# A graph layer's sums in four PSUM banks, with two output chunks begun together

**Trace summary.** The page is one execution under the profiler, slowest core; times in us unless marked ns, Lnnn a source line. Parts: engine busy times, 40 slices in busy tenths (PEclk is TensorE's granted clock), DMA queues, the critical chain, the costliest instruction groups (busy, mean ns, idle before and its releaser), DMA issues.

```text
span 1144.7 us, 20344 instructions
## 1 busy us (share of the span) xinstructions
PE 1125.9 (98%) x6055; PEld 940.5 (82%) x6055; DVE 851.8 (74%) x1502; ACT 667.7 (58%) x1369; POOL 402.1 (35%) x534
## 2 busy tenths in 40 slices
PE   9999999999999999999999999999999999999997
PEld 5677888888888888888888888888889788898786
DVE  8988788888777777778777777777888135187665
ACT  2676666666766666676767666666744223241362
POOL 2005475566565545555655545452000000002000
PEclk9999999999999999999999999999999999999999
DMA  8743622322222222222222222221101102022101
GB/s 250 297 153 140 204 83 70 91 70 90 71 86 74 89 71 85 75 78 82 74 87 69 89 71 88 72 86 43 38 1 64 48 12 98 0 93 74 37 1 46
DMA packets 28313, 95.91 MB, mean 84 GB/s; under 512 B 7109, under 2 KB 7359, under 8 KB 24178
## 3 DMA queue, kind: packets, MB, share of 16 engines
q0 software_dynamic: 18592, 54.42, 15.9%
q1 hardware_dynamic: 9552, 40.85, 10.2%
q10 hardware_dynamic: 130, 0.13, 0.0%
HBM read 86.52 MB, written 8.85 MB: 83 GB/s over the span
## 4 chain that ended last, share of the span: by engine, by line
PE 89%; DVE 5%; ACT 3%; DMA 1%; issue 1%; POOL 0%; SPq 0%; DVEq 0%; ACTq 0%; POOLq 0%
PE ps L1071 13%; PE ps L1073 13%; PE ps L1072 13%; PE ps L1064 10%; PE ps L1065 10%; PE ps L1066 10%; PE ps L1079 3%; PE ps L1169 3%; PE ps L1078 3%; PE ps L1168 3%; PE ps L1173 1%; PE ps L1197 1%; PE ps L1108 1%; DVE ended L1696 1%; PE ps L1122 1%; PE ps L1123 1%
## 5 line engine op out<-in xcount | busy, mean ns | idle before, releaser
L1071 PE MATMUL ps<-we_hi,s_hi 128*128 128x512 f32 x664 | 268.3, 404 | 0.3
L1073 PE MATMUL ps<-we_hi,s_lo 128*128 128x512 f32 x664 | 260.0, 392 | 0.0
L1072 PE MATMUL ps<-we_lo,s_hi 128*128 128x512 f32 x664 | 259.7, 391 | 0.0
L636 POOL DMA_INDIRECT xg<-h_dram,node_picks x166 | 175.9, 1060 | 96.7 <-POOL node_picks L626 66.3
L770 ACT ACTIVATE m_hi<-msg 128x512 fp32r<-128x512 f32 x166 | 105.0, 632 | 161.7 <-DVE msg L1810 161.7
L630 POOL DMA_INDIRECT rbf<-in_edge,edge_picks x162 | 166.1, 1025 | 49.3 <-issue 39.0
L1815 DVE TENSOR_TENSOR m_lo<-msg,m_hi 128x512 fp32r<-128x512 f32 x166 | 114.9, 692 | 56.1 <-ACT m_hi L770 55.9
L1073 PEld LDWEIGHTS ps<-we_hi,s_lo 128*128 128x128 f32 x664 | 124.6, 188 | 28.4
L1803 DVE TENSOR_TENSOR s_lo<-s,s_hi 128x1024 fp32r<-128x1024 f32 x83 | 101.7, 1226 | 60.7 <-ACT s_hi L764 60.7
L1071 PEld LDWEIGHTS ps<-we_hi,s_hi 128*128 128x128 f32 x664 | 125.0, 188 | 21.9 <-issue 0.6
L1072 PEld LDWEIGHTS ps<-we_lo,s_hi 128*128 128x128 f32 x664 | 125.4, 189 | 21.0
(11 more groups left out here) (323 smaller groups left out, 2422.8 us busy)
## 6 DMA issues: line engine op xcount, KB each, us to landing
fold_dram<-folded SPq DMA_DIRECT2D x6, 1024.0 KB, 8.9
wstage<-fold_dram SPq DMA_DIRECT2D x6, 1024.0 KB, 4.7
stage<-in_fold_a SPq DMA_DIRECT2D x3, 1024.0 KB, 16.8
stage<-in_fold_b SPq DMA_DIRECT2D x3, 1024.0 KB, 23.7
w_raw<-in_nodew SPq DMA_DIRECT2D x3, 1024.0 KB, 9.4
wstage<-in_selfw SPq DMA_DIRECT2D x3, 1024.0 KB, 5.1
xg<-h_dram,node_picks POOLq DMA_INDIRECT x166, 3.4
rbf<-in_edge,edge_picks POOLq DMA_INDIRECT x162, 2.8
```

The costliest lines, as they stand in the source:

```text
L636: pool.indirect_dma_start(xg[t.slot][:, j], None, h_dram, bass.IndirectOffsetOnAxis(ap=node_picks[t.slot][:, j:j + 1], axis=0)).then_inc(x ...
L1071: pe.matmul(outp, lh, rh, start=False, stop=False, skip_group_check=True)
L1072: pe.matmul(outp, lh, rl, start=False, stop=False, skip_group_check=True)
L1073: return pe.matmul(outp, ll, rh, start=False, stop=False, skip_group_check=True)
```

**Old kernel.**

| | before |
|---|---|
| median of 3 executions (lowest to highest) | 1144.94 us (1143.65 to 1146.83) |
| span of the profiled execution | 1144.7 us |
| PE busy | 1125.9 us (98%) |
| DVE busy | 851.8 us (74%) |
| ACT busy | 667.7 us (58%) |
| POOL busy | 402.1 us (35%) |
| share of PE in the chain that ended last | 89% |

**Reference program.**

```python
def _mean_agg(h, src, dst, n):
    s = jax.ops.segment_sum(h[src], dst, num_segments=n)
    deg = jax.ops.segment_sum(jnp.ones((src.shape[0],), h.dtype), dst, num_segments=n)
    return s / jnp.maximum(deg, 1.0)[:, None]

h = jax.nn.relu(feat @ W_init.T)
for l in range(3):
    h_self = h
    fwd_neigh = _mean_agg(h, src, dst, n) @ W_fwd[l].T
    bwd_neigh = _mean_agg(h, dst, src, n) @ W_bwd[l].T
    cat = jnp.concatenate((h_self, fwd_neigh, bwd_neigh), axis=1)
    h = jax.nn.relu(cat @ W_self[l].T)
```

**Modification.** The 16 sums of a layer rotate through 4 banks instead of 8, and a table gives the banks of the layer's other units. TensorE computes the self part (m = 0) of output chunks 0 and 1, then the rest of chunk 0, then the rest of chunk 1. VectorE makes the low part of the first weight before the first `scale` (it was after the third), of the second weight after the seventh (it was after the eleventh); ScalarE makes the second weight's high part ahead of sum 5 (it was sum 8). The low part of the counts, `adj_lo[0]`, is made by GpSimd once the high part is there, instead of by VectorE in the stage before the layers.

```diff
@@ -129,13 +129,32 @@
 
 
 H1_AT, MID2_AT, MID3_AT = places("h1", H1, "degrees"), places("mid2", MID, "product"), places("mid3", MID, None)
+SUM_UNITS, SUM_BANKS = 16, 4
+WOVEN_BANK = {("out", 0): 4, ("out", 1): 5, ("turn", 0): 6, ("out", 2): 7, ("turn", 1): 2, ("out", 3): 0, ("turn", 2): 1,
+              ("out", 4): 3, ("turn", 3): 4, ("turn", 4): 6}
+LAYER_BANKS = {i: i % SUM_BANKS for i in range(SUM_UNITS)}
+LAYER_BANKS.update({SUM_UNITS + at: WOVEN_BANK[what, c] for what, c, at in WOVEN})
+
+
 def layer_bank(n):
 
-    return (n if n < 16 else n + 1) % 8
+    return LAYER_BANKS[n]
+
+
+def last_bank(n):
+
+    return n % SUM_BANKS if n < SUM_UNITS else (n - 12) % 8
+
+
+def former_in_layer(n, last):
+
+    banks = {i: last_bank(i) for i in range(SUMROW + 2)} if last else LAYER_BANKS
+    mine = [i for i in banks if i < n and banks[i] == banks[n]]
+    return max(mine) if mine else max(i for i in LAYER_BANKS if LAYER_BANKS[i] == banks[n]) - LAYER_UNITS
 
 
 BANK = {u: u % 8 for u in range(UNIT["layer0"])}
-BANK.update({u: layer_bank(u - UNIT["layer2"]) for u in range(UNIT["layer2"], UNIT["lin_b"])})
+BANK.update({u: last_bank(u - UNIT["layer2"]) for u in range(UNIT["layer2"], UNIT["lin_b"])})
 BANK.update({UNIT["conv_a"] + i: b for i, b in enumerate((5, 6, 7, 4))})
 BANK.update({UNIT["last"] + c: c for c in range(C)})
 _rest = [UNIT["lin_b"] + c for c in range(C)] + [UNIT["conv_b"], UNIT["conv_b"] + 1]
@@ -147,7 +166,7 @@
     if BANK[_u] in _held:
         FORMER[_u] = _held[BANK[_u]]
     _held[BANK[_u]] = _u
-WEIGHT_TIMES = (0, 8)
+WEIGHT_TIMES = (0, 5)
 NC_BYTES = C * F * 4
 EPS = 1e-5
 
@@ -691,6 +710,8 @@
                     pool.tensor_tensor(adj_lo[0][:, c, d], diag[:, 1, c], adj_hi[0][:, c, d],
                                        op=ALU.subtract).then_inc(adj_self, 1)
 
+            pool.wait_ge(adj_whole, 1)
+            pool.tensor_tensor(adj_lo[0][:], acc3, adj_hi[0][:], op=ALU.subtract).then_inc(adj_split, 1)
             pool.wait_ge(w_split, 2 * 3 * LAYERS)
             add_loops()
 
@@ -954,6 +975,7 @@
                     return
                 out_and_turned(lambda n: count(16 + n), lambda n: ps[:, layer_bank(16 + n)])
 
+            act.wait_ge(adj_split, 1)
             with act.Fori(0, LAYERS - 1) as l:
                 layer(l, False)
             layer(LAYERS - 1, True)
@@ -1348,7 +1370,7 @@
                 mm.then_inc(filled, 2)
 
             def out_and_turn(made, unit_of, out_chunk):
-                for what, c, at in WOVEN:
+                for what, c, at in WOVEN[2:]:
                     if what == "out":
                         out_chunk(c, unit_of(at)).then_inc(filled, 1)
                         continue
@@ -1359,17 +1381,19 @@
                 def count(n):
                     return l * LAYER_UNITS + (UNIT["layer0"] + n)
 
+                bank_of = last_bank if last else layer_bank
+
                 def layer_unit(n):
 
-                    pe.wait_ge(freed, count(n - 6 if 16 <= n < 23 else n - 7))
-                    return ps[:, layer_bank(n)]
+                    pe.wait_ge(freed, count(former_in_layer(n, last) + 1))
+                    return ps[:, bank_of(n)]
 
                 pe.wait_ge(freed, count(OUT_AT[C - 2] + 1 - WOVEN_UNITS))
 
                 def sums(i, chunks):
                     d, f = i // 8, i % 8 // 2
                     cols, w = halves(i)
-                    b = layer_unit(i) if 0 in chunks else ps[:, layer_bank(i)]
+                    b = layer_unit(i) if 0 in chunks else ps[:, bank_of(i)]
                     fs = slice(f * P, f * P + P)
                     for c in chunks:
                         mm = by_adj(b[:, 0:w], (h_hi[:, c, fs], h_lo[:, c, fs]),
@@ -1379,16 +1403,16 @@
 
                 for i in range(2):
                     sums(i, range(C - 1))
-                turn_back(C - 1, ps[:, 6], l * C + C)
+                turn_back(C - 1, ps[:, WOVEN_BANK["turn", C - 1]], l * C + C)
                 pe.wait_ge(freed, count(OUT_END - WOVEN_UNITS))
                 for i in range(2):
                     sums(i, (C - 1,))
                 for i in range(2, 16):
                     sums(i, range(C))
 
-                def out_chunk(c, b):
+                def out_chunk(c, b, parts=range(3)):
                     n = slice(c * NC, c * NC + NC)
-                    for m in range(3):
+                    for m in parts:
                         if c == 0:
                             pe.wait_ge(w_split, l * 6 + 2 * (m + 1))
                         if c == 0 and m:
@@ -1400,8 +1424,14 @@
                                        m == 0 and k == 0, m == 2 and k == K - 1)
                     return mm
 
+                first_banks = [layer_unit(16 + c) for c in range(2)]
+                for c in range(2):
+                    out_chunk(c, first_banks[c], range(1))
+                for c in range(2):
+                    out_chunk(c, first_banks[c], range(1, 3)).then_inc(filled, 1)
+
                 if last:
-                    for c in range(C - 1):
+                    for c in range(2, C - 1):
                         out_chunk(c, layer_unit(16 + c)).then_inc(filled, 1)
                     pe.wait_ge(adj_self, 3 * C + 1)
                     for i in range(2):
@@ -2028,9 +2058,6 @@
                     if c == 0:
                         coefs(1, C - 1)
                 elif what == "degrees":
-                    if c == 0:
-                        dve.wait_ge(adj_whole, 1)
-                        dve.tensor_tensor(adj_lo[0][:], acc3, adj_hi[0][:], op=ALU.subtract).then_inc(adj_split, 1)
                     degree_rows(c, u)
                 elif what == "lin":
                     dve.wait_ge(act_done, done)
@@ -2078,7 +2105,7 @@
                         dve.wait_ge(freed, count(0))
                     else:
                         dve.wait_ge(z_lo_ready, l * 16 + i - 1)
-                    dve.tensor_tensor(z32[:, i % 2, 0:w], ps[:, i % 8, 0:w], rdeg[d][:, cols], op=ALU.mult).then_inc(freed, 1)
+                    dve.tensor_tensor(z32[:, i % 2, 0:w], ps[:, i % SUM_BANKS, 0:w], rdeg[d][:, cols], op=ALU.mult).then_inc(freed, 1)
 
                 def low(i):
                     cols, w = halves(i)
@@ -2092,12 +2119,13 @@
                     dve.tensor_tensor(w_lo[slot][:].rearrange("p k f -> p (k f)"), wstage[:],
                                       w_hi[slot][:].rearrange("p k f -> p (k f)"), op=ALU.subtract).then_inc(w_split, 1)
 
+                weight_low(0)
                 scale(0)
                 for i in range(1, 16):
                     scale(i)
                     low(i - 1)
-                    if i - 2 in WEIGHT_TIMES:
-                        weight_low(WEIGHT_TIMES.index(i - 2))
+                    if i - 1 == WEIGHT_TIMES[1]:
+                        weight_low(1)
                 low(15)
                 weight_low(2)
                 if last:
@@ -2116,7 +2144,7 @@
                         if c == 1:
                             dve.wait_ge(w_split, 2 * 3 * LAYERS + 1)
                             dve.tensor_tensor(lin2_lo[:], wstage[:], lin2_hi[:], op=ALU.subtract).then_inc(w_split, 1)
-                        node_out(count(16 + c), ps[0:NC, layer_bank(16 + c)], c)
+                        node_out(count(16 + c), ps[0:NC, last_bank(16 + c)], c)
                     return
                 out_and_turned(lambda n: count(16 + n), lambda n: ps[:, layer_bank(16 + n)], lambda n: acts(16 + n))
 
@@ -2128,6 +2156,7 @@
                 moments(2, c)
                 coefs(2, c)
 
+            dve.wait_ge(adj_split, 1)
             with dve.Fori(0, LAYERS - 1) as l:
                 layer(l, False)
             layer(LAYERS - 1, True)
```

**Estimate beforehand.** The prediction took TensorE to set the pace inside the three graph layers. First layer +1.2 us and the other two +3.2 us made +4.4 us, hence 1149.3 us, range 1145.0 to 1153.0 us.

**Outcome.** New time over old: 1.0106, so slower.

| | before | after |
|---|---|---|
| median (lowest to highest), 4 executions each | 1145.82 us (1143.65 to 1146.83) | 1158.86 us (1157.16 to 1159.10) |
| span of the profiled execution | 1144.7 us | 1157.3 us |
| ratio after / before, 95% interval | | 1.0106 [1.0087, 1.0125] |

What follows compares the result with a forecast made beforehand.

Steps and rivals of the forecast that it cites:

- The layers' term: Three graph layers: first layer 4.9 - 3.7 = +1.2 us, other two together +3.2 us, in all +4.4 us.
- The term for the side-by-side start: First layer: starting two output chunks side by side removes the wait for the third weight's low part, -3.7 us.
- The clock term: First layer: behind the fifth sum's 3.3 us late start, TensorE's lower clock costs again some 1.6 us.
- The strongest way to the other side: Ahead of the layers: moving the subtraction removes TensorE's 1.7 us wait; with no lower clock (-1.6), ends near 1146.0 us.

**Why the prediction was wrong.**

The prediction was 1149.3 us, in a range of 1145.0 to 1153.0 us, 4.4 us slower; measured were 1158.86 us, 13.0 us slower. The direction held and the size did not.

**The step that failed** was that moving the counts' subtraction from VectorE to GpSimd is free: that it only leaves VectorE ahead of the layers, where it held no path. It is the main cause of the loss, some 7 of the 13.0 us. GpSimd's subtraction lasts 6.94 us, against 3.41 us on VectorE, and starts in the middle of the first node MLP, the stage ahead of the layers, as soon as the counts' high part exists. A subtraction of VectorE with both inputs in SBUF that begins meanwhile lasts 6.44 us instead of 0.49 us and ends 0.35 us after GpSimd's; VectorE's low parts, the banks that they free and TensorE's next stage follow late, and TensorE's granted clock averages 0.72 instead of 1.00 in the 12 us behind. With only this subtraction moved in the kernel before, the time rose by 7.4 us, ratio 1.0067 [1.0050, 1.0084]; with it moved back in the changed kernel the loss fell from 13.0 to 5.0 us. Cut into five GpSimd instructions, with the same work, it held VectorE's subtractions for about 0.6 us each and the loss was 7.7 us instead of 13.0. Each held subtraction ended 0.34 us behind a piece. So the hold lasts until the GpSimd instruction ends. The changed kernel's trace loses 8.1 us ahead of the layers, and about 1.5 us of this are not GpSimd's: TensorE's granted clock was 0.79 over 8 us before GpSimd began, and 1.00 in the trace of the kernel before. So 6.6 us are left to the hold there. The prediction checked whether anyone waits for the result and not what runs beside the instruction.

The Trainium skill states this in "SBUF — State Buffer": by its section "Who interferes with whom", a VectorE instruction with two SBUF inputs contends with a GpSimd instruction that reads SBUF, and by its section "SBUF: two separate sides" the one that starts first has the shared ports for the whole instruction while the other fully blocks. The trace agrees, with 6.44 us against 0.49 us. By "Who interferes with whom" in the same page of the Trainium skill, `tensor_reduce` does not contend on this chip; here, too, the trace agrees, for VectorE's reductions took 0.79 us beside GpSimd's five pieces and 0.80 us without.

**The layers' term** was forecast as +4.4 us. It came out as 3.8 us in the changed kernel's trace. With the subtraction back on VectorE the time was 5.0 us longer than before, by the ratio's interval 3.0 to 6.8 us, and the layers 5.9 us longer in that kernel's trace. The waits at the fifth sum were forecast as 3.3, 1.9 and 1.9 us and were 3.13, 1.74 and 1.74 us. The mechanism is shown by taking it apart: four banks with the weight splits at their old places made the kernel 3.1 us faster, ratio 0.9973 [0.9961, 0.9985]; the new splits with eight banks gave 1.0007 [0.9998, 1.0017], 1.9 us slower at most. So the new splits cost some 8 us with four banks (from 3.1 us faster to 5.0 us slower) and little with eight. With four banks the fifth sum needs the first scaling, and with the early split VectorE spends 2.3 us before that scaling.

**The term for the side-by-side start**, -3.7 us in the first layer, held in kind: the wait of 2.14 us and the lower clock behind it are gone from the changed kernel, and the kernel with only the banks and the chunks, whose new wait at the fifth sum is 1.0 us, gained 3.1 us. The chunks were not tried without the banks.

**The clock term** of 1.6 us behind the first layer's stall was right in kind: behind the 3.13 us wait the granted clock was 0.86 from 874 to 886 us. Behind the waits of 1.74 us it stayed at 1.00 in this trace, as forecast. But with the subtraction on VectorE, and with GpSimd's in five pieces, the third layer's wait of 1.75 and 1.74 us was followed by a clock of 0.86 over 12 us and by matmuls of 0.47 us instead of 0.31, which the forecast had at nothing. So the length of the wait does not settle it, and that it stayed at 1.00 in the changed kernel's trace is luck in part.

**The strongest way to the other side**, that taking the subtraction off VectorE removes a wait of TensorE ahead of the layers, came true in small: TensorE's waits for the transposed high parts there fell from 1.7 us in total to 0.7 us, with a new one of 0.4 us beside them, and were back at 1.7 us with the subtraction back on VectorE. It could not show against the hold.

**What to carry to other kernels.**

Before work goes to an idle engine, look at what the others do in the very stretch where it will run, not only at who needs its result: here an engine at 35% held the one that frees the banks. A GpSimd instruction over SBUF is best kept away from VectorE's subtractions of two SBUF tensors; a later place for it was not tried here. Cutting it into five pieces made the loss smaller, but at 7.7 us it was still larger than the 5.0 us with the subtraction on VectorE. Fewer banks alone cost one wait of 1.0 us, and an earlier side job alone on the engine that frees them at most 1.9 us; together they kept TensorE waiting in every layer. So try the parts of such a change one at a time.

**What the runs showed of the hardware that was not expected.**

VectorE's hold behind GpSimd appears as one long busy instruction (6.44 us for 128x314, its neighbours 0.47), not as idle time with a releaser, so the list of waits blames VectorE. No semaphore stands between the two instructions: in this kernel the engines do not meet only at semaphores. VectorE's reductions over 125x626 elements ran at 0.79 us beside GpSimd's subtractions, and those over 125x3130 at 3.40 us beside GpSimd's work in the last layer of the kernel before and 3.41 us ahead of it, so not every VectorE instruction is held.

The granted clock after the same 1.84 us wait ahead of the first node MLP, behind the same work, was 0.79 from 806 to 814 us in three of the eight kernels' traces and 1.00 in the others. Three of these kernels have the subtraction on VectorE and four banks, and their programs are the same up to the layers: with 0.79 the stretch ahead of the layers took 42.95 us, with 1.00 it took 41.43 and 41.44 us. So the clock there is worth 1.5 us, a third of the 5.0 us that the layers lose, and differs between executions of the same instructions. What decides it stays open. From the windows view of after, then of before:

```profile
806.00:814.00 8.00, 6.16 (x35) 5.96 (x33) 7.37 (x12) 6.36 (x9) 0.14 (x2) 0.79 0.00 0
```

```profile
806.00:814.00 8.00, 6.16 (x43) 6.01 (x42) 7.37 (x11) 7.67 (x10) 0.14 (x2) 1.00 0.07 10
```
